# Last attention of a two-layer decoder: query, key and value projections in three one-pass terms

## The edit

The weights of the last attention are split on GpSimd into a rounded part and the rest, behind GpSimd's own work in the experts' block. In the last attention the normalised input and the context are split too: ScalarE writes the rounded parts (xn_t, c_high), VectorE subtracts to get the rests (xn_low, c_low). Each of the three projections becomes three one-pass terms. The splitting of the two weights that were split before goes by chunks now.

```diff
         if ctx_t is not None:
             c_t = sb("c_t", [P, 2, KC, S])
+            c_high = sb("c_high", [P, 2, KC, S], F32R)
+            c_low = sb("c_low", [P, 2, KC, S], F32R)
...
                 def load(b, par):
-                    waits(sp, v_p_done, b - 1)
+                    waits(sp, c_low_done, b - 1)
...
                 if split:
                     w_high, w_low = w_in
+                    width = 2 * D if ctx_t is None else D
                     for n, (left, right) in enumerate(((xn_t, w_high), (xn_t, w_low), (xn_low, w_high))):
                         if n == 2:
                             pe.wait_ge(xn_low_done, b + 1)
                         for c in range(KC):
-                            last = pe.matmul(qk_bank[:], left[:, par, c, :], right[:, c, 0:2 * D],
+                            last = pe.matmul(qk_bank[:, 0:width], left[:, par, c, :],
+                                             right[:, c, 0:width],
                                              start=n == c == 0, stop=n == 2 and c == KC - 1)
-                elif rotated:
-                    for c in range(KC):
-                        pe.matmul(qk_bank[:, 0:D], xn_t[:, par, c, :], w_in[:, c, 0:D],
-                                  start=c == 0, stop=c == KC - 1)
-                    pe.wait_ge(c_loaded[par], 8 * (b - par) + 16)
-                    for c in range(KC):
-                        last = pe.matmul(qk_bank[:, D:2 * D], c_t[:, par, c, :], w_in[:, c, D:2 * D],
-                                         start=c == 0, stop=c == KC - 1)
+                    if ctx_t is not None:
+                        pe.wait_ge(c_high_done, b + 1)
+                        for n, (left, right) in enumerate(((c_high, w_high), (c_high, w_low),
+                                                           (c_low, w_high))):
+                            if n == 2:
+                                pe.wait_ge(c_low_done, b + 1)
+                            for c in range(KC):
+                                last = pe.matmul(qk_bank[:, D:2 * D], left[:, par, c, :],
+                                                 right[:, c, D:2 * D],
+                                                 start=n == c == 0, stop=n == 2 and c == KC - 1)
...
                     w_high, w_low = w_in
-                    terms = ((xn_t, w_high), (xn_t, w_low), (xn_low, w_high))
+                    x_high, x_low = (xn_t, xn_low) if ctx_t is None else (c_high, c_low)
+                    terms = ((x_high, w_high), (x_high, w_low), (x_low, w_high))
                 else:
-                    terms = ((xn_t if ctx_t is None else c_t, w_in),)
+                    terms = ((xn_t, w_in),)
...
                                       xn_t[:, par, :, :].rearrange("p c t -> p (c t)").bitcast(F32),
                                       ALU.subtract).then_inc(xn_low_done, 1)
+                if live(0) and ctx_t is not None:
+                    dve.wait_ge(c_high_done, t + 1)
+                    waits(dve, v_p_done, t - 1)
+                    dve.tensor_tensor(c_low[:, par, :, :].rearrange("p c t -> p (c t)"),
+                                      c_t[:, par, :, :].rearrange("p c t -> p (c t)"),
+                                      c_high[:, par, :, :].rearrange("p c t -> p (c t)").bitcast(F32),
+                                      ALU.subtract).then_inc(c_low_done, 1)
...
                                    ACT.Copy).then_inc(xn_t_done, 1)
+                if live(0) and ctx_t is not None:
+                    act.wait_ge(c_loaded[par], 8 * (t - par) + 16)
+                    waits(act, v_p_done, t - 1)
+                    act.activation(c_high[:, par, :, :].rearrange("p c t -> p (c t)"),
+                                   c_t[:, par, :, :].rearrange("p c t -> p (c t)"), ACT.Copy
+                                   ).then_inc(c_high_done, 1)
                 if live(SC):
                     exps(t - SC, 1)
...
             pipeline(pool, body, 3, 2)
+            if pool_after is not None:
+                pool_after(pool)
...
+            def halve(pool, n, chunks=range(KC)):
+                pool.wait_ge(loaded[n][0], 16)
+                for c in chunks:
+                    pool.tensor_copy(high[n][:, c, :], weights[n][:, c, :]).then_inc(halved[n], 1)
+                    pool.wait_ge(halved[n], 2 * c + 1)
+                    pool.tensor_tensor(low[n][:, c, :], weights[n][:, c, :],
+                                       high[n][:, c, :].bitcast(F32), ALU.subtract
+                                       ).then_inc(halved[n], 1)
...
-                    expert_bias, [loaded["L0_router"], (experts_split, 2 * KC)])
+                    expert_bias, [loaded["L0_router"], (halved["L0_experts"], 2 * KC)],
+                    pool_after=lambda pool: halve(pool, "L1_xattn_w_in"))
...
-            heads_attention(nc, "l1x", x, k, w["L1_xattn_w_in"], w["L1_xattn_w_out"],
-                            batch_rope=l1_rope, ctx_t=a["ctx_t"],
-                            loads=[loaded["L1_xattn_w_in"], loaded["L1_xattn_w_out"]])
+            heads_attention(nc, "l1x", x, k, (high["L1_xattn_w_in"], low["L1_xattn_w_in"]),
+                            w["L1_xattn_w_out"], batch_rope=l1_rope, ctx_t=a["ctx_t"],
+                            loads=[(halved["L1_xattn_w_in"], 2 * KC), loaded["L1_xattn_w_out"]])
```

More of the change, by code:

```diff
@@ L155, in heads_attention @@
             c_t = sb("c_t", [P, 2, KC, S])
+            c_high = sb("c_high", [P, 2, KC, S], F32R)
+            c_low = sb("c_low", [P, 2, KC, S], F32R)
             c_loaded = [sem(f"c_loaded{i}") for i in range(2)]
+            c_high_done, c_low_done = sem("c_high_done"), sem("c_low_done")
         if rotated:
@@ L817, in context_attention, with experts @@
         clear(nc, sems)
-def experts(nc, name, x, k, w_router, router_bias, w_experts, expert_bias, loads):
+def experts(nc, name, x, k, w_router, router_bias, w_experts, expert_bias, loads,
+            pool_after=None):
     with ExitStack() as ctx:
@@ L1547, in decoder @@
             expert_bias = big("expert_bias", [E, D])
[L1549 to L1554, removed]
+            high, low, halved = {}, {}, {}
+            for n in ("L0_attn_w_in", "L0_experts", "L1_xattn_w_in"):
+                high[n] = big(f"{n}_high", list(weights[n].shape), F32R)
+                low[n] = big(f"{n}_low", list(weights[n].shape), F32R)
+                halved[n] = sem(f"{n}_halved")
+            def halve(pool, n, chunks=range(KC)):
[6 more added lines that the diff above has]
+                                       ).then_inc(halved[n], 1)
             with ExitStack() as part:
@@ L1604, in _ @@
                 def _(pool):
[L1605 to L1610, removed]
+                    halve(pool, "L0_attn_w_in")
                 @block.scalar
@@ L1683, in decoder @@
             w = weights
[L1685 to L1696, removed]
+            heads_attention(nc, "l0a", x, k, (high["L0_attn_w_in"], low["L0_attn_w_in"]),
+                            w["L0_attn_w_out"],
                             qkv_bias=rows_of["L0_attn_bias"], out_bias=rows_of["L0_attn_bo"],
                             mask=causal, rope=l0_rope,
-                            loads=[(attn_split, 2), loaded["L0_attn_w_out"]],
+                            loads=[(halved["L0_attn_w_in"], 2 * KC), loaded["L0_attn_w_out"]],
                             x_arrives={0: x_loaded[0], 4: x_loaded[1]},
-                            pool_after=split_experts)
+                            pool_after=lambda pool: halve(pool, "L0_experts"))
             context_attention(nc, "l0x", x, k, w["L0_xattn_w_in"], l0_xattn_bq, l0_xattn_bk,
                               rows_of["L0_xattn_bv"], a["ctx_t"], [loaded["L0_xattn_w_in"]])
-            experts(nc, "l0f", x, k, w["L0_router"], rows_of["L0_router_b"], (experts_high, experts_low),
-                    expert_bias, [loaded["L0_router"], (experts_split, 2 * KC)])
+            experts(nc, "l0f", x, k, w["L0_router"], rows_of["L0_router_b"], (high["L0_experts"], low["L0_experts"]),
+                    expert_bias, [loaded["L0_router"], (halved["L0_experts"], 2 * KC)],
+                    pool_after=lambda pool: halve(pool, "L1_xattn_w_in"))
             heads_attention(nc, "l1a", x, k, w["L1_attn_w_in"], w["L1_attn_w_out"], mask=window,
```

## The program it belongs to

```python
def _L1_xattn_ref(tgt, src, tgt_pos, src_pos, Wq, Wkv, Wo, q_norm_w, k_norm_w):
    # tgt: normalised x; src: ctx_1024 (32, 128, 256); 16 heads of 16
    q = (tgt @ Wq).reshape(b, n, h, hd).transpose(0, 2, 1, 3)
    kv = (src @ Wkv).reshape(b, m, 2, h, hd)
    k = kv[:, :, 0].transpose(0, 2, 1, 3)
    v = kv[:, :, 1].transpose(0, 2, 1, 3)
    q = rope(rms_norm(q, q_norm_w), tgt_pos)
    k = rope(rms_norm(k, k_norm_w), src_pos)
    attn = softmax(einsum('bhnd,bhmd->bhnm', q, k) / hd ** 0.5, axis=-1)
    x = einsum('bhnm,bhmd->bhnd', attn, v)
    return x.transpose(0, 2, 1, 3).reshape(b, n, h * hd) @ Wo

x = x + _L0_attn_ref(_layernorm(x), ...)
x = x + _L0_xattn_ref(_layernorm(x), ctx_1024, ctx_1024, ...)
x = x + _L0_ffn_ref(_layernorm(x), ...)                       # 8 experts
x = x + _L1_attn_ref(_layernorm(x), ...)
x = x + _L1_xattn_ref(_layernorm(x), ctx_1024, pos, pos, ...)
x = x + _L1_ffn_ref(_layernorm(x), ...)                       # quantised
```

## Where the time went without the edit

| | |
|---|---|
| time, median of 3 runs | 1713.88 us |
| profiled execution: time / span | 1714.25 / 1711.5 us |
| mean granted TensorE clock | 0.947 of full speed |
| TensorE matmul busy | 1464.5 us, 86% of the span |
| VectorE busy | 1127.2 us, 66% |
| ScalarE busy | 674.2 us, 39% |
| GpSimd busy | 534.1 us, 31% |
| last attention: first and last projection of queries | start at 1166.3 and 1484.1 us |

### Its profile

How to read it: one execution, slowest core, us unless ns; L and a number is a source line. 1 busy time by engine, 2 the same in 40 slices (tenths; PEclk the granted TensorE clock), 3 DMA queues, 4 the chain that set the end, 5 groups by cost and what they waited for, 6 DMA issues and landing times. The chain is left out here.

```text
span 1711.5 us, 45661 instructions
## 1 busy us (share of the span) xinstructions
PE 1464.5 (86%) x16654; PEld 1100.0 (64%) x16654; DVE 1127.2 (66%) x2829; ACT 674.2 (39%) x1590; POOL 534.1 (31%) x652
## 2 busy tenths in 40 slices
PE   2899999997998999997999999985999999822866
PEld 1677777765996777775777777754777777611323
DVE  4777777763776888885444444434776777757987
ACT  0344444432332111111444444432555555533844
POOL 2333323350111111110000000006888888714007
PEclk9999999998999999998999999997999999975987
DMA  7000000000110000000000000000000000010002
GB/s 261 2 2 0 0 0 0 0 2 16 34 31 19 1 0 0 0 0 1 2 1 0 0 0 0 2 2 16 15 12 12 15 12 13 8 51 0 1 7 92
DMA packets 31919, 26.98 MB, mean 16 GB/s; under 512 B 3033, under 2 KB 30177, under 8 KB 31585
## 3 DMA queue, kind: packets, MB, share of 16 engines
q1 hardware_dynamic: 30528, 25.64, 4.6%
q10 hardware_dynamic: 1312, 0.29, 0.1%
HBM read 21.73 MB, written 4.19 MB: 15 GB/s over the span
## 5 line engine op out<-in xcount | busy, mean ns | idle before, releaser
L605 POOL TENSOR_TENSOR l1x_rms<-l1x_sum_sq,minus_half 128x32 f32<-128x32 f32 x32 | 185.1, 5785 | 2.5
L928 DVE SCALAR_TENSOR_TENSOR x_all<-l0f_pair,l0f_weight,x_all 128x256 f32 (+1 forms) x256 | 123.2, 481 | 34.1 <-PE l0f_pair L894 27.0
L501 DVE TENSOR_TENSOR x_all<-l1a_o_bank,x_all 128x256 f32 (+1 forms) x32 | 13.6, 425 | 138.4 <-PE l1a_o_bank L368 138.4
L122 POOL TENSOR_TENSOR l1a_var_eps<-l1a_mean_var,eps 128x1 f32<-128x1 f32 x32 | 6.1, 191 | 315.1 <-DVE l1a_mean_var L116 315.1
L509 ACT ACTIVATE l1a_probs_t<-l1a_scores 128x512 f32<-128x512 f32 x128 | 73.7, 616 | 65.6 <-PE l1a_scores L334 65.6
L509 ACT ACTIVATE l0a_probs_t<-l0a_scores 128x512 f32<-128x512 f32 x128 | 73.7, 617 | 65.1 <-PE l0a_scores L334 65.1
L589 POOL TENSOR_TENSOR l0a_by_sin<-l0a_qk,tables 128x256 f32<-128x256 f32 x64 | 58.3, 930 | 128.0 <-DVE l0a_qk L441 128.0
L417 DVE TENSOR_REDUCE l0a_neg_max<-l0a_scores 128x4 f32<-128x512 f32 x128 | 79.4, 682 | 28.1 <-PE l0a_scores L303 28.1
L417 DVE TENSOR_REDUCE l1a_neg_max<-l1a_scores 128x4 f32<-128x512 f32 x128 | 79.4, 683 | 25.1 <-PE l1a_scores L303 24.8
L894 PE MATMUL l0f_pair<-experts_high,l0f_xn_high 128*128 128x512 f32 x256 | 89.7, 431 | 0.0
L417 DVE TENSOR_REDUCE l1x_neg_max<-l1x_scores 128x4 f32<-128x512 f32 x128 | 79.5, 683 | 8.6 <-PE l1x_scores L296 8.1
(11 more groups left out here) (330 smaller groups left out, 4008.8 us busy)
## 6 DMA issues: line engine op xcount, KB each, us to landing
l0x_c_t<-in_ctx_t SPq DMA_DIRECT2D x32, 128.0 KB, 2.1
l1x_c_t<-in_ctx_t SPq DMA_DIRECT2D x32, 128.0 KB, 2.1
out<-x_all SPq DMA_DIRECT2D x8, 512.0 KB, 2.9
x_all<-in_x SPq DMA_DIRECT2D x1, 3584.0 KB, 13.1
L_experts_sb<-in_L_experts SPq DMA_DIRECT2D x1, 2048.0 KB, 12.1
L_attn_w_in_sb<-in_L_attn_w_in SPq DMA_DIRECT2D x2, 768.0 KB, 9.3
L_xattn_w_in_sb<-in_L_xattn_w_in SPq DMA_DIRECT2D x2, 768.0 KB, 14.6
l1f_down_raw<-in_w_down SPq DMA_DIRECT2D x1, 704.0 KB, 6.8
```

What stands on the lines that cost most here:

```text
L122: pool.tensor_tensor(n.var_eps[:, par, :], n.mean_var[:, par, 1:2], k.eps[:, 0:1], ALU.add).then_inc(n.eps_added, 1)
L501: dve.tensor_tensor(seq(x, b), out_p, seq(x, b), ALU.add).then_inc(x_done, 1)
L605: pool.tensor_tensor(rms[:], sum_sq[:], k.minus_half[:, 0:2 * H], ALU.pow).then_inc(rms_done, 1)
L928: dve.scalar_tensor_tensor(seq(x, b), pair_banks[e // 2][:, e % 2 * D:(e % 2 + 1) * D], weight[:, par, e:e + 1], seq(x, b), ALU.mult, ALU. ...
```

## Forecast, written ahead of the run

The prediction took three TensorE waits, on VectorE and ScalarE, to set the last attention's body, with c_high lengthening ScalarE's path: 1713.9 + 10 (c_high) + 2 (disturbed cosine product) = 1726 us, between 1709 and 1738.

## On the chip

Change in run time: +0.39%.

The changed kernel took 1723.01 us (median of 10 runs, 1720.15 to 1725.79); the kernel before, run beside it, 1716.76 us (10 runs, 1711.63 to 1718.31). The ratio is 1.0039, with a 95% interval of 1.0028 to 1.0049: 6.3 us slower. The profiled execution took 1721.6 us, its span is 1719.8 us.

The account below looks back on a forecast made before the run.

Parts of the forecast that it names:

- the path: Last attention, ScalarE: c_high between first and second exponential delays o_t and the last exponential, 0.3 to 0.42 us per body.
- TensorE's gain counts for nothing: Last attention: projections save at most 0.6 us per body, ahead of waits for VectorE and ScalarE, so none is counted.
- the sum: Whole kernel: 1713.9 us plus 10 us for c_high plus 2 us for the disturbed cosine product, 1726 us.
- the way to the other side: Last attention: TensorE's work sets the body, c_high fits a ScalarE gap; 19 us off, 1695 us; chance of faster 0.14.
- VectorE's two subtractions fit into its gap: Last attention: two subtractions of about 0.41 us fit VectorE's gap of about 2.4 us before the output projection.
- splitting the weights under the experts is hidden: Experts' block: GpSimd's splitting of the weights should be hidden; no time counted.
- The main term: Last attention, ScalarE: c_high adds 0.3 to 0.42 us in each of 32 bodies, 10 to 13 us.
- The term with the wrong basis: Last attention: GpSimd's sine product starts ahead of VectorE's cosine product more often, up to 0.3 us per body, 2 us counted.
- The base: Whole kernel before the change: 1713.9 us, to which the forecast's added terms were summed.

## Looking back

### Why the prediction was right in direction and path, and too high in size

The forecast was 1726 us, 12 us slower than 1713.88 us, between 1709 and 1738. Measured were 1723.0 us, against 1716.8 us for the kernel before in the same runs: 6.3 us, 0.39% (0.28 to 0.49%) slower.

- **Main cause: one small ScalarE operation between two exponentials.** The split needs the rounded context c_high; its copy of 0.41 us stands between the first and second of four exponentials, and the last of these releases TensorE's next scores. That it lies on the path was forecast, and held. It costs 0.30 us in each steady body of the pipeline (one batch, about 10 us): 0.30 us come off when the same copy is moved to where ScalarE was idle, and 0.30 us are added when it alone is put into the kernel before. The move took the ratio from 1.0039 to 0.9999; the copy alone gave 1.0037.
- **That TensorE's gain counts for nothing.** Held. The query projection moves on in 0.70 us, the middle of the forecast 0.65 to 0.75 us, and TensorE comes 0.29 us earlier to its wait for the rotated queries and keys, which grew from 0.46 to 0.76 us. With c_high moved to where ScalarE is idle, and GpSimd's product with the sines of the rotary embedding held back until VectorE's product with the cosines starts, the three-term version took 1709.6 us; plain float32 with the sine product held back took 1707.6 us, and the stage 350.5 us in both. The size of the gain was put too high: the forecast took 0.1 to 0.2 us off each projection and 0.6 us off a body, although 0.73 us less 0.65 to 0.75 us leaves at most 0.08 us. The traces show 0.29 us for queries and keys together and nothing for the values, which took 0.73 us before and 0.78 us after. Since the gain was counted at nothing, this left the sum alone; the way to the other side, 19 us faster, rested on it.
- **That VectorE's two subtractions fit into its gap.** Held: they take 0.42 us each, and VectorE's wait for the output projection shrank from 2.41 to 1.61 us. In the two versions just named, one with and one without the subtractions, the stage was equally long.
- **That splitting the weights under the experts is hidden.** Held: GpSimd does it from 768.8 to 774.3 us, and the stage behind the experts starts at 790.8 us, against 790.7 us in the kernel before.
- **The main term: c_high at 0.3 to 0.42 us for 32 bodies, 10 to 13 us.** The steady bodies bear out the lower end, which the sum used: 32 times 0.30 us is 9.6 us. The cost is not up to 0.42 us, because consecutive ScalarE operations overlap: c_high takes 0.41 us, and the next starts 0.31 us after it. The Trainium skill (ScalarE: Activation LUTs, section "What ACT_TABLE_LOAD costs") states an overlap of about 93 ns for back-to-back activations; 0.41 less 0.31 agrees. In whole times the copy measured less, 6 to 10 us: 6.4 us alone in the kernel before, 6.9 us when moved, 10 us when moved with the sine product also later (1.0013 to 0.9955).
- **The term with the wrong basis: 2 us for GpSimd's sine product now starting ahead of VectorE's cosine product.** It does so in nearly every body (30 and 29 of 32 cosine products over 0.8 us, in two profiles; 0.69 us when the cosine product starts first). But the forecast counted only what is added, and the kernel before also collides, in 11 and 17 of 32 bodies in two profiles, at a higher price each: with the two products started together, four bodies with one collision fell from 40.96 to 40.60 us there, four bodies with four collisions from 42.57 to 41.71 us here, 0.36 against 0.21 us a collision. By estimate that is 4 or 6 us before (11 or 17 times 0.36) and 6 us after (30 times 0.21), so the collision added 0 to 2 us. In whole times it even took about 4 us off the difference: started together, the changed kernel lost 4.5 us and the kernel before 8.6 us, and the change then cost about 11 us (1.0013 against 0.9950). Which of the two holds is open.
- **The base.** The three runs at hand had a median of 1713.88 us; ten gave 1716.76 us. So the forecast time came out 3 us off where the forecast difference was nearly twice the measured one: that the time is so close is luck.

Left open is a part of the size. The last attention alone took 10.3 us more in one pair of profiles and 8.1 us in the other, near the 9.6 us of the steady bodies; the whole took 4.8 to 8.4 us more by the interval. In the first pair the attention ahead, which the change does not touch, took 359.3 us in the changed kernel and 363.0 us in the kernel before. In the second pair it took 363.0 us in both; there the span grew by 7.6 us and the time by 6.5 us, since the time was 3.0 us longer than the span before (1717.3 against 1714.3 us) and 1.85 us longer after (1723.75 against 1721.9 us). So about 1 us of the gap lies outside the span; why, and how often the attention ahead takes 359.3 us in either kernel, was not shown.

### What to carry to other kernels

Before a busy engine is relieved, find which engine's last signal it waits for on either side of the work; work ahead of such a wait is free, and relieving it buys a longer wait. An engine that is busy 40% of the time can hold the path: on ScalarE, 0.3 us between the exponentials cost as much as the whole change, 0.3 us behind o_wide nothing. When an earlier result releases two engines that use the same memory, say which starts first: one more wait on GpSimd took 0.5% off the kernel before and 0.26% off the changed one.

### What the runs showed of the hardware that was not expected

A VectorE product that starts behind GpSimd's ended 1.27 us after GpSimd's start, whether it had started 0.12 or 0.29 us after it; started 0.01 or 0.07 us ahead, it took 0.69 us. A start 0.02 us behind is enough to lose, as in the second profile of the kernel before:

```profile
1219.91 0.72 POOL L589 TENSOR_TENSOR l1x_by_sin<-l1x_qk,l_rope 128x256 f32<-128x256 f32 x1 [1.05 <-ACT l1x_qk L537]
1219.93 1.25 DVE L447 TENSOR_TENSOR l1x_by_cos<-l1x_qk,l_rope 128x512 f32<-128x512 f32 x1 [0.21 <-DVE l1x_qk_rot L432]
```

So a few hundredths of a microsecond decide, and the same program had 11 collisions in one execution and 17 in another, with 3 us between the two in the length of the stage. In the bodies shown, GpSimd's two instructions took 1.85 to 1.96 us in all in either order: the one that meets VectorE's product is the long one.

One profile of less TensorE work showed a lower clock: without the third terms the mean granted clock in the stage's first 45 us was 0.67, between the levels 0.5 (1.2 GHz) and 1 (2.4 GHz), where two profiles of the changed kernel had 0.74 and 0.71. That the lower clock follows from less work was not shown.
